# Attention kernel: maxima of the context in units of 512 keys, value result turned by VectorE, seven shared banks, a new order of 101 steps

### What is the reference?

```python
att = jnp.einsum('bhqd,bhkd->bhqk', q, k) * scale              # 16 heads of 16, 512 x 512, causal
y = jnp.einsum('bhqk,bhkd->bhqd', jax.nn.softmax(att, axis=-1), v)
attc = jnp.einsum('bhqd,bhkd->bhqk', qc, kc) * scale           # 512 x 1601
y = y + jnp.einsum('bhqk,bhkd->bhqd', jax.nn.softmax(attc, axis=-1), vc)
y = y.transpose(0, 2, 1, 3).reshape(x.shape[0], T, C)
return y @ Wp + bp
```

### What was edited?

All of it is in `stage_attend`, apart from one wait count in the next stage.

- **Maxima.** Cross units are 512 keys wide, three per query tile (24). The 65 keys left over are taken with one key more (`XR` = 66) for all four query tiles of a pair in one unit: 2 units of eight small matmuls. The self part has five units: "last" (query tile 3, 512 keys) and "ends" (tile 2 with 384 keys beside tile 0 with 128) for each pair, and "second" (tile 1 of both pairs). That makes 31 instead of 40.
- **Result.** VectorE reads OP itself and turns each block of 32 x 32 with one instruction into TO; the self step also takes the reciprocals of both. GpSimd multiplies and adds. ScalarE's copy and TensorE's transposes are gone. The next A into OP now waits for VectorE. With queries now spread differently over partitions, an item is stored by four DMAs, one per head, in runs of 16 floats.
- **Banks.** ST and R become one tensor PS of seven banks. A planner `homes()` walks the list of steps with fixed costs and gives each score step two banks, each maxima or shift step two neighbouring banks; TensorE waits for the former users of a bank.
- **Order.** A string of 101 letters.

```diff
-        NU, NP, NB = 3, 3, 3
+        NU, NP, NB = 3, 3, 7
+        NQB = T // 32
-        O = [r_.sb(f"O{k}", [P, T]) for k in range(2)]
-        den = r_.sb("den", [P, 2, 2, QT * 2])
-        ST = [r_.ps(f"ST{i}", [P, T]) for i in range(NB)]
-        R = [r_.ps(f"R{i}", [P, 2, T]) for i in range(2)]
+        TO = [r_.sb(f"TO{u}", [P, 2, NQB, 32]) for u in range(2)]
+        den = [r_.sb(f"den{u}", [P, 2, NQB]) for u in range(2)]
+        PS = r_.ps("PS", [P, NB, T])
...
-        XC = 402
-        XOFF = [0, 400, 800, TC - XC]
-        mtiles = [("x", p, q, c) for p in range(2) for q in range(QT) for c in range(4)]
+        XT = TC - TC % T
+        XR = TC - XT + 1
+        mtiles = [("x", p, q, c) for p in range(2) for q in range(QT) for c in range(TC // T)]
+        mtiles += [("r", p) for p in range(2)]
-        mtiles += [("s", p, q) for p in range(2) for q in range(QT)]
+        mtiles += [t for p in range(2) for t in (("last", p), ("ends", p))] + [("second",)]
...
-        ORDER = ("AMSMASMAMSAMSMASMAMSAMSMASMASMOSAMSMASMA"
-                 "SHAMSMASMAMSAMSMASMAMSAMSMASMAMSAMSMASMA"
-                 "MSAMSMAASHMASMMSAASMMSMSASMOSA")
+        ORDER = ("AOSSMAAMSMASMASMASMASMASMASMASMMSASHAMSMAASMASMASM"
+                 "ASMAMSAMSAMSAMSMASMAMSAASMSMSASHAOSMMSAMSASMSAASMSA")
...
+                if e[0] == "ST":
+                    pairs = [(i, j) for i in range(NB) for j in range(NB) if i != j and free[i] <= free[j]]
+                    a, b = min(pairs, key=lambda x: (10 * max(pe, free[x[1]]) + 3 * max(pe, free[x[0]]), sum(x)))
+                else:
+                    a, b = min(((i, i + 1) for i in range(NB - 1)), key=lambda x: (max(pe, free[x[0]], free[x[1]]), -x[0]))
...
+                    dst = YS[n // NG].rearrange("(m r) t c -> r t m c", m=QT)
+                    for h in range(G):
+                        c0 = n % NG * GC + h * D
+                        sp.dma_start(dst[:, :, :, c0:c0 + D],
+                                     ysum[n % 2][32 * h:32 * h + 32, :, :].rearrange("r (t m) d -> r t m d", m=QT)
+                                     ).then_inc(s_yst[n % 2] if n < NI - 1 else early.s_ylast, 16)
...
+                    pool.tensor_tensor(yk[:, :, :, :], TO[n % 2][:, :, :, 0:D], dk, ALU.mult).then_inc(s_ym, 1)
...
+                def output(n, kind):
+                    dve.wait_ge(s_av, av_done[n, LAST if kind == SELF else CTXT - 1])
+                    if n >= 2 and kind == CROSS:
+                        dve.wait_ge(s_ym, n - 1)
+                    t = TO[n % 2]
+                    dve.transpose(t[:, kind].rearrange("p b e -> p (b e)"), OP[:, :]).then_inc(s_oe, 1)
+                    if kind == SELF:
+                        dve.wait_ge(s_oe, 2 * (n + 1))
+                        dve.reciprocal(den[n % 2][:, :, :], t[:, :, :, D]).then_inc(s_rc, 1)
...
-                    elif e[0] == "AV" and e[2] in (CTXT - 1, LAST) and e[3] == halves(e[2])[-1]:
-                        act.wait_ge(s_av, av_done[e[1:3]])
-                        act.activation(O[kind_of(e[2])][:, :], OP[:, :], ACT.Copy).then_inc(s_oe, 1)
...
+                def vacated(e, which):
+
+                    users = [before[e][i] for i in which if before[e][i] is not None]
+                    maxima = [slot[u] + 1 for u, _ in users if u[0] != "ST"]
+                    exps = [NST * u[1] + u[2] * G + 2 * u[3] + h + 1 for u, h in users if u[0] == "ST"]
+                    if maxima:
+                        pe.wait_ge(s_drain, max(maxima))
+                    if exps:
+                        pe.wait_ge(s_ex, max(exps))
...
-                        for q in range(QT):
-                            for h in range(2):
-                                r0 = slice(64 * h, 64 * h + 64)
-                                ins = pe.transpose(buf[:, h, q * 64:(q + 1) * 64], O[e[2]][r0, q * P:(q + 1) * P], idf[r0, r0])
```

220 lines of the change are left out of this document (129 added, 91 removed).

### What did one profiled run look like?

How to read it: one execution, slowest core, us unless ns; L and a number is a source line. 1 busy time by engine, 2 the same in 40 slices (tenths; PEclk the granted TensorE clock), 3 DMA queues, 4 the chain that set the end, 5 groups by cost and what they waited for, 6 DMA issues and landing times. The chain is left out here.

```text
span 2442.2 us, 55819 instructions
## 1 busy us (share of the span) xinstructions
PE 2327.3 (95%) x20454; PEld 1492.5 (61%) x20454; DVE 1848.9 (76%) x3107; ACT 1558.1 (64%) x3328; POOL 1080.9 (44%) x663
## 2 busy tenths in 40 slices
PE   7997999999999999999999999898999989999996
PEld 7984444444444444444444444587887868878785
DVE  6768999999999999999999997375434645544647
ACT  3331888888888888888888888643344434433442
POOL 0225756564647464646565651115224153232514
PEclk9996999999999999999999999888999999999998
DMA  6998665545464546464545430542344323322623
GB/s 243 333 315 159 101 101 80 90 78 90 75 91 76 89 79 88 82 86 84 86 84 84 86 60 13 187 166 86 98 132 128 92 84 101 96 74 78 188 83 109
DMA packets 172466, 272.01 MB, mean 111 GB/s; under 512 B 48276, under 2 KB 115064, under 8 KB 170808
## 3 DMA queue, kind: packets, MB, share of 16 engines
q1 hardware_dynamic: 158856, 231.81, 42.6%
q0 software_dynamic: 12288, 33.57, 4.5%
q10 hardware_dynamic: 1072, 3.23, 0.6%
HBM read 165.20 MB, written 101.98 MB: 109 GB/s over the span
## 5 line engine op out<-in xcount | busy, mean ns | idle before, releaser
L867 ACT ACTIVATE at_P<-at_ST 128x512 f32<-128x512 f32 (+4 forms) x2176 | 1092.2, 558 | 233.5 <-PE at_ST L910 187.6
L820 DVE TENSOR_REDUCE f_part<-at_R 128x2 f32<-128x804 f32 x1024 | 953.4, 991 | 45.5 <-PE at_R L898 27.6
L925 PE MATMUL at_OP<-at_P,at_V 128*32 128x256 f32 x8192 | 621.7, 383 | 3.6 <-ACT at_O L875 0.8
L910 PE MATMUL at_ST<-at_Q,at_K 64*128 64x512 f32 (+4 forms) x1428 | 324.6, 428 | 0.9 <-ACT at_P L867 0.9
L925 PEld LDWEIGHTS at_OP<-at_P,at_V 128*32 128x32 f32 x8192 | 172.8, 108 | 248.7 <-ACT at_P L867 183.0
L808 POOL TENSOR_SCALAR_AFFINE_SELECT at_P<-at_P 128x512 f32<-128x512 f32 x128 | 81.5, 637 | 495.9 <-ACT at_P L867 495.9
L898 PE MATMUL at_R<-at_K,at_Q 64*128 64x402 f32 x1344 | 272.2, 401 | 2.0 <-POOL at_Q L116 2.0
L910 PEld LDWEIGHTS at_ST<-at_Q,at_K 64*128 64x128 f32 (+1 forms) x1428 | 155.1, 181 | 127.0 <-ACT at_P L867 112.4
L817 DVE TENSOR_REDUCE f_mx<-at_R 128x2 f32<-128x256 f32 (+3 forms) x256 | 204.5, 820 | 34.6 <-PE at_R L891 28.9
L1849 POOL DMA_INDIRECT ex_gb<-expert_rows,c_IDX x128 | 127.2, 993 | 231.3 <-DVE ex_ab L1906 136.9
L1056 POOL DMA_INDIRECT sorted<-c_XR,c_IDX x128 | 127.3, 994 | 227.1 <-DVE c_bcmp L1132 87.3
(11 more groups left out here) (252 smaller groups left out, 4539.0 us busy)
## 6 DMA issues: line engine op xcount, KB each, us to landing
f_kraw<-k_rows SPq DMA_DIRECT2D x372, 88.0 KB, 5.3
f_qraw<-q_rows SPq DMA_DIRECT2D x372, 64.0 KB, 2.8
expert_rows<-ex_rb SPq DMA_DIRECT2D x148, 128.0 KB
ex_xb<-sorted SPq DMA_DIRECT2D x72, 256.0 KB
v_items<-pj_vbuf SPq DMA_DIRECT2D x8, 2176.0 KB, 8.0
f_kraw<-k_rows SPq DMA_DIRECT2D x186, 88.1 KB, 5.6
k_rows<-pj_kpart SPq DMA_DIRECT2D x16, 800.5 KB, 4.3
sorted<-f_zero SPq DMA_DIRECT2D x74, 128.0 KB, 3.9
```

The lines of the kernel that those rows point to most:

```text
L820: dve.tensor_reduce(part[:, :, p, q, c], buf[:, :, 0:XC], AX.X, ALU.max).then_inc(s_drain, 1)
L867: act.activation(Pt[(NKT * n + s) % NP][0:rows, h, c0:T], ST[(NST * n + s * G + h) % NB][0:rows, c0:T], ACT.Exp, scale=SCALE).then_inc(s_e ...
L910: pe.matmul(ST[t % NB][0:rows, c0:T], K[n % NU][half, p, keys], Q[n % NU][half, kind, p, c0:T], start=True, stop=True).then_inc(s_st, 1)
L925: ins = pe.matmul(OP[32 * h:32 * h + 2 * D, at], V[n % 2][0:rows, key_tile(s), h, :], Pt[(NKT * n + s) % NP][0:rows, h, at], start=s in (0 ...
```

### What were the times without the change?

| | us |
|---|---|
| median of the timed runs | 2397.11 (2393.63 to 2398.27, 3 runs) |
| profiled execution, first to last instruction | 2442.2 |
| PE busy | 2327.3 |
| VectorE busy | 1848.9 |
| ScalarE busy | 1558.1 |
| GpSimd busy | 1080.9 |
| from 240 to 1550 us: PE, VectorE, ScalarE, GpSimd busy | 1303.2, 1189.5, 1118.3, 722.8 |

### Faster or slower?

Faster: a run takes 1.3% less time than it did.

The changed kernel takes 2363.35 us, the median of 4 runs (2361.12 to 2366.14), against 2397.69 (2393.63 to 2398.82) for the kernel before on the same chip. The ratio is 0.9866, with a 95% interval of 0.9851 to 0.9880: 29 to 36 us less. 2369 was forecast.

What follows compares the result with a forecast made beforehand. A loop over VectorE and TensorE bounds each turn: 30.8 + 0.5 + 8.5 + 0.6 = 40.4 us, 0.9 under 41.30; times 31, -28 from 2397.1. Forecast 2369 us, own range 2350 to 2386 (2340 to 2410 overall).

Steps and rivals of the forecast that it cites:

- The four legs: One item's turn cut in four across VectorE and TensorE; claimed 40.4 us in sum, 0.9 less than 41.30.
- VectorE's leg: First reduction of an item's context to the one gathering them: 30.8 us, 32.08 before, bounds 30.5 and 31.2.
- VectorE decides by a narrow margin: In the context stretch, VectorE's 30.8 us stands over TensorE's 30.4, so VectorE sets the length.
- The 0.3 for gaps: In the context stretch on VectorE, 0.3 us for gaps where TensorE delivers slower than 1.18.
- the 0.53 that I had made of the rule: Left-over unit on TensorE by the skill's weight-load rule: 4 x 0.13 = 0.53 us instead of 0.3.
- The row of the transposes: Profile row of the result's transposes on TensorE: four weight pairs in 0.22 us, taken to speak against the weight-load rule.
- Gathering to H2 to M1: Gathering reduction to the turning of maxima for the shift, 0.5 us, then to the next item's first maxima unit, 8.5.
- TensorE's leg: Turning of maxima for the shift to the next item's first maxima unit: 8.5 us, bounds 8.0 and 8.9.
- The inferred wait before A32: TensorE's wait ahead of the 32nd value product (0.70 against 0.34) goes, -0.36 us, if score banks caused it.
- The new wait: Value products 2 and 28 must wait for VectorE's turning of their bank; under 0.3 us before the former.
- rival (b): VectorE's turning takes 1.3 us instead of 0.68, a 0.6 delay per turn; 19 us back, time 2388; chance 0.10.
- Rival (c): Small stores hold back the shift rows; at 60 ns per piece 1.8 us late, time 2425; chance 0.13.

Runs made afterwards that it cites:

- the short products: Changed kernel whose 24 cross maxima units multiply only 256 of 512 keys on TensorE, VectorE reading those twice: 2330.21 us, ratio 0.9733.
- the doubled turning: Changed kernel in which VectorE turns OP twice in each O step (end of a value result): 2399.67 us, ratio 1.0021.
- the missing masks: Changed kernel without the small masking products of the self maxima units on TensorE: 2354.2 us, ratio 0.9831.

### Why was the prediction right, and where it was not?

**The total.** 2369 forecast, 2363.35 measured, inside the forecast's own range of 2350 to 2386. The four legs were forecast at 30.8 + 0.5 + 8.5 + 0.6 = 40.4 and came at 30.69 + 0.37 + 8.36 + 0.67 = 40.09.

**VectorE's leg.** The length was right, the reason not, and that it was right is partly luck: the two engines' forecasts lay 0.1 apart, so it hardly mattered which one was named. "VectorE decides by a narrow margin" is the step that failed: TensorE alone needs 30.45 (forecast 30.4), VectorE alone 29.75 (forecast 30.5). The mis-sized term is VectorE's. Its reductions of 1024 elements follow each other at 15.14/13 = 1.16, not 1.178, and in the short products the whole first chain ran at 12.67/11 = 1.15; 24 x 0.025 is 0.6. I had lowered the mean of 1.222 by the 0.044 found at 804 elements; at 1024 successive rows overlap by 0.06. The shift holds VectorE 0.73 (695.31 to 696.04), not 0.89. The 0.3 for gaps came out as 0.24 between the engines. The 66-key units are 0.71 as forecast.

**The left-over units on TensorE.** 0.41 and 0.45 from start to start, between my 0.3 and the 0.53 that I had made of the rule. In the profile's PEld rows the four pairs of loads of such a unit start 0.11 apart (710.75, 710.85, 710.96, 711.08), so four pairs take 0.43 and their columns go on behind them. That agrees with the Trainium skill's rule (TensorE: Matmul & The Clock Gate, LDWEIGHTS), 107 ns for 128 columns. The 0.53 was wrong because I had added the columns to every load. The row of the transposes was the wrong neighbour to lean on: their loads start only 0.06 apart.

**Gathering to H2 to M1.** 0.37 and 8.36, as forecast within 0.15. But it was called TensorE's leg, "in which VectorE has air". With the two turnings VectorE is 8.40 of 9.40 busy in it, and the doubled turning and the missing masks show that of VectorE's work about 0.8 counts there, of TensorE's about 0.5. I had not added up VectorE in this leg. The inferred wait before A32 did go: 0.70 to 0.41, 0.29 of the 0.36 hoped for, which fits score banks as its cause without showing it.

**The new wait.** STREAM_TRANSPOSE takes 0.71, nearest to the row of 512 elements (0.68) as chosen, so rival (b) with 1.3 is out; and the doubled turning, which is what (b) describes, cost 36 us where (b) had 19, because both turnings count and not one. A2 waits 0.18 (forecast under 0.3), A28 not at all. What holds A2 is VectorE's work ahead of the turning: that starts without a wait right behind the last self unit (720.40 to 721.54), and A2 comes 0.15 behind its end.

**The stores.** Rival (c) did not occur: in 1000 us one first score waited for the shift rows (0.52), and the piece size makes no difference. In the microsecond behind H2 the DMA share and the rate are

```profile
713.00:714.00 1.00, 1.00 (x20) 0.51 (x12) 0.50 (x3) 1.00 (x4) 0.00 (x0) 1.00 1.76 92
714.00:715.00 1.00, 1.00 (x18) 0.56 (x12) 0.96 (x3) 0.99 (x4) 0.64 (x1) 1.00 0.48 44
```

so the queue is nearly empty 1.5 us after H2 (its last small pieces go 2.4 after) and not 4.3. The DMA packets in the traces give the price: a piece of 256 bytes holds an engine 43 ns on average (the 44 of the prediction), one of 64 bytes 18 ns, so 2048 of them take 2.4 us on 16 engines. That agrees with the 2.5 that the prediction had estimated from the Trainium skill's figures (DMA: Bandwidth & Descriptors, Why small descriptors are slow) and not with 5.6. Here the page was the better guide than the assumption that a small piece takes as long as a large one.

**The rest.** Thirty turns gave 30.6 us by the gathering reductions, where 31 x 0.9 = 28 was forecast; the second turn took 44.05 where it took 41.3 before, so that it lost 2.7 instead of gaining 1.2, with a wait from a bank assignment that I had not walked through and a clock that I had taken as 1.00. The start came 1.07 earlier, as forecast, but the first turn gave 0.3 of it back (46.79 against 46.50), as it waits for item 1's keys. In the last item, from the last gathering to the store, 0.5 was gained, and from the store's first issue to the read-back 2.0 lost with three more issues; net +1.5 against +1. That adds to 29.8 at the end of the stage, inside the interval of 29 to 36 for the whole. Where the other 4 us of the medians' difference would lie stays open: the profiled execution of before has a span 44 over its own median, with the excess behind the attention stage, so the rest can't be compared row by row.

**What was right for too simple a reason.** The prediction priced the parts as if each stood for itself, some 1.3 us here and 0.4 there. The sum held because it was made for the set in its own order. Asked for one part alone, the same arithmetic said 12 to 25 us less for the maxima units, which cost 60 more, and 3 to 15 less for the turning, which cost 20 more.
